# VectorE's copy of outputs moved behind the first of the three one-hots that follow the picks

## The chip, the core and the metric

The kernel runs on one core of one Trainium2 chip. The metric is the device time of one execution in microseconds (us); lower is better. Three runs of the kernel before gave 380.2, 381.7 and 382.96 us; the median is 381.7 us.

## The reference

A recommendation tower. For each of 2048 samples, 26 rows are looked up in 26 embedding tables (128 wide); together with the dense features they make 27 vectors, whose pairwise dot products go, beside the dense features, through three layers:

```python
e = stack([tbl_f[ids[:, f]] for f in range(26)], axis=1)
combined = concatenate([dense[:, None, :], e], axis=1)          # 2048 x 27 x 128
inter = einsum('bfd,bgd->bfg', combined, combined)[:, TRIU_I, TRIU_J]
h = concatenate([dense, inter, dense], axis=1)                  # 2048 x 607
h = maximum(h @ W_top1 + b_top1, 0)                             # 512
h = maximum(h @ W_top2 + b_top2, 0)                             # 256
y = h @ W_top3                                                  # 2048 x 1
```

## The kernel before

**Tiles.** The samples are worked on in 16 tiles of 128; two tiles are a pair (256 samples), and the layers and the output copy go pair by pair. The order of work on every engine is written out by hand; semaphores join the engines.

**Two ways of looking up.** Sixteen tables (all but ten of those with 1000 rows; 18 in the first two tiles) are fetched from HBM: GpSimd (`gather`, L273) issues one indirect DMA for each tile and table, 260 in all, in groups of four into a ring of six places. TensorE turns each group by transposes (`turn`, L293, waits on the group's DMA semaphore), ScalarE copies the result into `xt`. The other ten tables stay in SBUF and are looked up by matmul: VectorE makes for a pair and a table a one-hot of eight chunks 128x256 (`make_hot`, L501: eight tensor_scalar instructions at L510, int16 ids against the row number), and TensorE multiplies it with the table (`look`, L302: 16 matmuls at L311). The one-hots have a ring of two, so the one-hot number n waits for look n-2 (`s_looked`, L508), and look n waits for one-hot n (`s_hot`, L306).

**The main loop.** In tile t (1 to 15) VectorE makes two one-hots; in even tiles from 4 on it does `relu2` of an earlier pair (L530); it flips the Gram matrices of tile t-1 from PSUM to SBUF (`flip`, L521); picks part of the pairs out of them (`pick`, L482, five copies at L494); in even tiles from 4 on it copies the outputs of the pair t/2-2 from PSUM to `y_sb` (`put_y`, L539, one copy 1x256 at L494, which waits for `layer3`, L373); and it makes three more one-hots (L566). In an even tile the one-hots before the flip are those of tables 7 and 8 of the pair, the three behind are that of table 9, and those of tables 0 and 1 of the next pair. In tile 14 only the one of table 9 is left to make.

**TensorE in an even tile** runs: look 5, turn, half a Gram, look 6, turn, `layer2`, half a Gram, look 7, turn, `layer3`, look 8, `turn_pairs(t-2)` (L330; it writes the PSUM bank that holds the outputs, so it waits for `put_y` through `s_y`, L336), turn, look 9, `turn_pairs(t-1)`. Then look 0 of the next pair. SyncE loads the ids of a later pair when the one-hot of table 9 is done (L206), stores the outputs when `put_y` is done, and then loads dense features.

In the profile's rows a transpose of fetched rows is L299, of pairs L340; a look is L311, `layer3` is L377, the output copy is `y_sb<-pmix` at L494.

Of the kernel before, what the change touches and what calls it, by code (L numbers as in the profile page):

```python
# [52 lines left out]
STEP = NHOT // 2  # L53
# [39 lines left out]
def build(nc, dense_t, ids, ids_hot, tables, hot_tables, w1p, w1a, w1b, b1, w2, b2, w3, out):  # L93
    with ExitStack() as ctx:
# [77 lines left out]
        def wait(eng, s, value):  # L172

            if value > 0:
                eng.wait_ge(s, value)
# [22 lines left out]
        def width(b):  # L198

            return P * len(BATCHES[b])  # L200
# [281 lines left out]
        def pick(eng, copy, t, rects, engine):  # L482

            eng.wait_ge(s_flip, HALVES * (t + 1))
            wait(eng, s_pp, t - 1)
            for s, c, r, off in rects:
                last = copy(pairs[:, t % 2, off:off + c * r].rearrange("p (c r) -> p c r", c=c),
                            turned[:, s:s + c, 0:r])
            last.then_inc(s_pick[engine], 1)

        @block.vector
        def _(dve):
            def copy(dst, src):
                return dve.tensor_copy(dst, src)  # L494

            def low_part(n):
                dve.wait_ge(s_high, n + 1)
                dve.tensor_tensor(table_sb[:, n, 1, :, :], stage[:, n % 2, :, :],  # L498
                                  table_sb[:, n, 0, :, :].bitcast(F32), ALU.subtract).then_inc(s_low, 1)

            def make_hot(k, table):  # L501

                at = LOOK_AT[k] + table
                if (k, table) == (0, 0):
                    dve.wait_ge(s_ids_begin, 16)
                elif (k, table) == (0, 2) or k > 0 and table == 0:
                    dve.wait_ge(s_ids_hot[k % 2], 16 * (k // 2 + 1))
                wait(dve, s_looked, at - RING + 1)  # L508
                for v in range(VC):
                    last = dve.tensor_scalar(onehot[:, at % RING, v, :], ids_16[:, k % 2, table, :], row_of[:, v:v + 1],  # L510
                                             None, ALU.is_equal)
                last.then_inc(s_hot, 1)

            def make_hot_until(at, end):

                for n in range(at, min(end, LOOK_AT[-1])):
                    k = [n < a for a in LOOK_AT].index(True) - 1
                    make_hot(k, n - LOOK_AT[k])
                return max(at, min(end, LOOK_AT[-1]))

            def flip(t):  # L521
                if t == 0:
                    dve.wait_ge(s_low, NHOT)
                dve.wait_ge(s_gram, HALVES * (t + 1))
                for s in s_pick:
                    wait(dve, s, t)
                dve.transpose(turned.rearrange("p j (b c) -> p j b c", b=HALVES),  # L527
                              pgram[:, :, 0:BG * NJ].rearrange("p b (c j) -> p j b c", c=BG)).then_inc(s_flip, HALVES)

            def relu2(b):  # L530
                n = width(b)
                dve.wait_ge(s_l2, b + 1)
                wait(dve, s_l3, b)
                for m in range(M2):
                    last = dve.tensor_scalar(h2[:, m, 0:n], pmix[:, m * n:m * n + n], b2_sb[:, m:m + 1], 0.0,  # L535
                                             ALU.add, ALU.max)
                last.then_inc(s_r2, 1)

            def put_y(b):  # L539
                dve.wait_ge(s_l3, b + 1)  # L540
                wait(dve, s_out, 16 * b)
                copy(y_sb[:, 0:width(b)], pmix[0:1, 0:width(b)]).then_inc(s_y, 1)

            dve.memset(xt[:, :, P * NF:ROW], 0.0).then_inc(s_pads, 1)
            for k in range(2):
                dve.memset(pairs[:, k, PAIRS:KP * P], 0.0).then_inc(s_pads, 1)
            dve.wait_ge(s_row_of, 1)

            made = 0
            for n in range(PER_PAIR[0]):  # L550
                made = make_hot_until(made, n + 1)
                low_part(n)
            made = make_hot_until(made, PER_PAIR[0] + RING)
            for n in range(PER_PAIR[0], NHOT):
                low_part(n)
            dve.wait_ge(s_w1ab, 32)
            dve.tensor_tensor(w1_sb[:, KP, :], w1_sb[:, KP, :], w1b_sb, ALU.add).then_inc(s_w1, 1)
            for t in range(1, TILES):
                made = make_hot_until(made, made + 2)
                if t % 2 == 0 and t >= 4:  # L560
                    relu2(t // 2 - 2)
                flip(t - 1)
                pick(dve, copy, t - 1, RECTS[0::2], 0)
                if t % 2 == 0 and t >= 4:
                    put_y(t // 2 - 2)
                made = make_hot_until(made, made + STEP - 2)  # L566
            t = TILES - 1
            pair, one, two = len(BATCHES) - 3, len(BATCHES) - 2, len(BATCHES) - 1
            relu2(pair)
            put_y(pair)  # L570
            flip(t)
            pick(dve, copy, t, RECTS[0::2], 0)
            relu2(one)
            put_y(one)
            dve.wait_ge(s_l3, two)
            for m in range(M2):
                dve.wait_ge(s_l2, two + m + 1)
                dve.tensor_scalar(h2[:, m, 0:P], last_ph2[m], b2_sb[:, m:m + 1], 0.0, ALU.add, ALU.max).then_inc(s_r2, 1)
            put_y(two)
# [154 lines left out]
```

## Time and profile before

| | us |
|---|---|
| median of three runs | 381.7 |
| the profiled execution, device time | 381.18 |
| its span, first to last instruction | 379.4 |
| TensorE matmul busy | 344.7 (91%) |
| TensorE weight load busy | 310.3 (82%) |
| GpSimd busy (260 indirect DMAs) | 271.3 (72%) |
| VectorE busy | 239.9 (63%) |
| ScalarE busy | 130.2 (34%) |

The 1.8 us between span and device time lie around the first and last instruction. Times in rows are microseconds from the span's start. A timeline row is the start, the length, engine, line, operation and tiles, the count merged into the row, and in brackets the idle time of the engine before it and what ended it. "PE" is TensorE's matmuls, "PEld" its weight loads, DVE is VectorE, ACT ScalarE, POOL GpSimd.

### The profile page before, as it was taken

The numbers are of one execution on the slowest core, as the hardware profiler recorded it, in microseconds if no ns is written. First come the engines' busy times: TensorE is split into PE (matmuls) and PEld (weight loads), VectorE is DVE, ScalarE is ACT, GpSimd is POOL, SyncE is SP. The second block draws the span as 40 slices with busy tenths as digits, with TensorE's granted clock in tenths as the row PEclk, the third lists the DMA queues.
The fourth block names the chain that finished last, engine by engine and source line by source line (L and its number), as shares of the span: only waits on it lengthen the run. The fifth ranks groups of instructions, "written<-read, shape, count | busy, mean of one in ns | idle before, by whom it ended". The sixth has DMA issues, their size and how long they took to land.

```text
span 379.4 us, 14013 instructions
## 1 busy us (share of the span) xinstructions
PE 344.7 (91%) x6120; PEld 310.3 (82%) x6120; DVE 239.9 (63%) x761; ACT 130.2 (34%) x287; POOL 271.3 (72%) x267
## 2 busy tenths in 40 slices
PE   1776799799999999989999799999999999998877
PEld 1665698689989998878989799888998989886676
DVE  4999987576659737766558466487475866541111
ACT  2555442333324243333414233143332434142221
POOL 6777777777778777877778777787778877777000
PEclk9999999899999999999999899999999999999999
DMA  6868922421213221132123212231212121212000
GB/s 243 256 182 279 298 66 53 126 59 51 57 50 119 53 57 50 44 127 58 50 59 111 61 52 57 54 116 52 57 52 50 37 59 48 61 42 59 16 3 1
DMA packets 14222, 31.54 MB, mean 83 GB/s; under 512 B 5257, under 2 KB 7058, under 8 KB 14162
## 3 DMA queue, kind: packets, MB, share of 16 engines
q0 software_dynamic: 8320, 17.06, 17.1%
q1 hardware_dynamic: 5842, 13.60, 10.6%
q8 instruction: 48, 0.79, 0.8%
q14 instruction: 12, 0.10, 0.1%
HBM read 30.63 MB, written 0.01 MB: 81 GB/s over the span
## 4 chain that ended last, share of the span: by engine, by line
PE 62%; POOL 24%; issue 9%; DMA 4%; DVE 0%; ACT 0%
PE p_hot L311 26%; POOL emb L279 24%; PE ph L358 12%; PE pgram L325 10%; PE pmix L369 5%; PE p_fetch L299 5%; DMA emb<-tbl,ids_sb 3%; PE pmix L377 1%; PE pmix L340 1%; PE pgram L404 1%; PE p_hot L358 0%; DMA ids_sb<-ids 0%; PE p_hot L394 0%; ACT h L634 0%; DVE y_sb L494 0%
## 5 line engine op out<-in xcount | busy, mean ns | idle before, releaser
L279 POOL DMA_INDIRECT emb<-tbl,ids_sb x260 | 270.5, 1040 | 80.2 <-issue 78.0
L510 DVE TENSOR_SCALAR onehot<-ids,row_of 128x256 fp32r<-128x256 int16 x624 | 191.2, 378 | 74.5 <-PE p_hot L311 70.0
L311 PE MATMUL p_hot<-onehot,table_sb 128*128 128x256 f32 x1248 | 172.8, 293 | 16.0 <-DVE onehot L510 13.7
L311 PEld LDWEIGHTS p_hot<-onehot,table_sb 128*128 128x128 f32 x1248 | 158.0, 195 | 22.7 <-issue 13.4
L584 ACT ACTIVATE xt<-p_hot 128x256 f32<-128x256 f32 x78 | 50.9, 652 | 164.2 <-PE p_hot L311 164.1
L325 PE MATMUL pgram<-xt 128*32 128x26 f32 x4096 | 54.6, 194 | 9.0 <-issue 5.7
L325 PEld LDWEIGHTS pgram<-xt 128*32 128x32 f32 x4096 | 45.4, 109 | 21.1 <-issue 18.3
L584 ACT ACTIVATE xt<-p_fetch 128x512 f32<-128x512 f32 (+1 forms) x66 | 46.3, 702 | 9.1 <-PE p_fetch L299 8.9
L299 PE MATMUL p_fetch<-ident,emb 128*128 128x128 f32 x260 | 39.4, 274 | 6.1 <-DMA emb<-tbl,ids_sb 5.9
L358 PE MATMUL ph<-late,w_sb 128*128 128x256 f32 (+1 forms) x180 | 42.8, 374 | 0.6 <-ACT h L634 0.6
L299 PEld LDWEIGHTS p_fetch<-ident,emb 128*128 128x128 f32 x260 | 30.3, 140 | 9.0 <-DMA emb<-tbl,ids_sb 7.3
L358 PEld LDWEIGHTS ph<-late,w_sb 128*128 128x128 f32 x180 | 32.4, 190 | 4.5 <-issue 0.8
L527 DVE STREAM_TRANSPOSE late<-pgram 128x832 f32<-128x832 f32 x16 | 16.8, 1050 | 24.9 <-issue 18.2
L369 PE MATMUL pmix<-h,w_sb 128*128 128x256 f32 (+1 forms) x128 | 27.5, 367 | 0.0
L369 PEld LDWEIGHTS pmix<-h,w_sb 128*128 128x128 f32 x128 | 22.7, 190 | 2.7
L634 ACT ACTIVATE h<-ph,b_sb 128x256 f32<-128x256 f32 (+1 forms) x30 | 12.4, 464 | 35.4 <-PE ph L358 35.4
L535 DVE TENSOR_SCALAR late<-pmix,b_sb 128x256 f32<-128x256 f32 (+1 forms) x16 | 6.7, 463 | 23.4 <-PE pmix L369 23.4
L358 PE MATMUL ph<-dense_sb,w_sb 128*128 128x256 f32 (+1 forms) x60 | 17.4, 372 | 0.0
L584 ACT ACTIVATE table_sb<-late 128x1024 fp32r<-128x1024 f32 x10 | 10.6, 1060 | 18.0 <-DMA late<-tbl 18.0
L584 ACT ACTIVATE pairs<-late 128x18 f32<-128x18 f32 (+1 forms) x64 | 9.7, 232 | 10.1 <-DVE late L527 10.1
L498 DVE TENSOR_TENSOR table_sb<-late,table_sb 128x1024 fp32r<-128x1024 f32 x10 | 12.5, 1255 | 0.0
L358 PEld LDWEIGHTS ph<-dense_sb,w_sb 128*128 128x128 f32 x60 | 11.2, 190 | 1.4
(47 smaller groups left out, 77.0 us busy)
## 6 DMA issues: line engine op xcount, KB each, us to landing
late<-tbl SPq DMA_DIRECT2D x10, 512.0 KB, 3.6
ids<-ids_hot SPq DMA_DIRECT2D x7, 640.0 KB, 4.2
emb<-tbl,ids_sb POOLq DMA_INDIRECT x260
dense_sb<-dense_t SPq DMA_DIRECT2D x8, 128.0 KB, 4.1
w_sb<-w1p SPq DMA_DIRECT2D x1, 768.0 KB
ids<-ids_hot SPq DMA_DIRECT2D x1, 512.0 KB
w_sb<-w SPq DMA_DIRECT2D x1, 512.0 KB
w_sb<-w1a SPq DMA_DIRECT2D x1, 256.0 KB, 6.8
```

Source lines behind the costliest of these rows:

```text
L279: pool.indirect_dma_start(out=emb[:, i % PLACES, n, :], out_offset=None, in_=tables[f], in_offset=bass.IndirectOffsetOnAxis(ap=ids_sb[:, t ...
L299: last = pe.transpose(p_fetch[:, i % 2, n, :], emb[:, i % PLACES, n, :], ident[:])
L311: last = pe.matmul(p_hot[:, at % 2, 0:WIDE], table_sb[:, table, part, v, :], onehot[:, at % RING, v, :], start=(part == 0 and v == 0), sto ...
L325: last = pe.matmul(pgram[SLOTS * q:SLOTS * q + SLOTS, half, c * NJ:c * NJ + NJ], xt[:, t % XT, first:first + SLOTS], xt[:, t % XT, first + ...
L358: last = pe.matmul(layer1_bank(b, part)[:, at * n:at * n + n], w1_sb[:, c, bass.ts(m, P)], rhs, start=(c == 0), stop=(c == K1 - 1))
L369: last = pe.matmul(pmix[:, m * n:m * n + n], w2_sb[:, c, bass.ts(m, P)], h1[:, c, 0:n], start=(c == 0), stop=(c == K2 - 1))
L498: dve.tensor_tensor(table_sb[:, n, 1, :, :], stage[:, n % 2, :, :], table_sb[:, n, 0, :, :].bitcast(F32), ALU.subtract).then_inc(s_low, 1)
L510: last = dve.tensor_scalar(onehot[:, at % RING, v, :], ids_16[:, k % 2, table, :], row_of[:, v:v + 1], None, ALU.is_equal)
L527: dve.transpose(turned.rearrange("p j (b c) -> p j b c", b=HALVES), pgram[:, :, 0:BG * NJ].rearrange("p b (c j) -> p j b c", c=BG)).then_i ...
L535: last = dve.tensor_scalar(h2[:, m, 0:n], pmix[:, m * n:m * n + n], b2_sb[:, m:m + 1], 0.0, ALU.add, ALU.max)
L584: return act.activation(dst, src, ACT.Copy)
L634: last = act.activation(h1[:, m, 0:n], layer1_bank(b, part)[:, at * n:at * n + n], ACT.Relu, bias=b1_sb[:, m:m + 1])
```

## The change

In every even tile from 4 to 14 the output copy is put behind the first of the one-hots that follow the picks. Nothing is added or removed.

```diff
                 flip(t - 1)
                 pick(dve, copy, t - 1, RECTS[0::2], 0)
+                made = make_hot_until(made, made + 1)
                 if t % 2 == 0 and t >= 4:
                     put_y(t // 2 - 2)
-                made = make_hot_until(made, made + STEP - 2)
+                made = make_hot_until(made, made + STEP - 3)
```

On VectorE, in tile 4 (and alike in tiles 6, 8, 10 and 12), these rows stood behind the picks (40 one-hot instructions are five one-hots, three of this tile and two of the next):

```order
L494 COPY pairs<-late 128x45
L494 COPY pairs<-late 128x63
L494 COPY pairs<-late 128x52
L494 COPY y_sb<-pmix 1x256
L510 TENSOR_SCALAR onehot<-ids,row_of 128x256 x40
L527 STREAM_TRANSPOSE late<-pgram 128x832
```

and now:

```order
L494 COPY pairs<-late 128x45
L494 COPY pairs<-late 128x63
L494 COPY pairs<-late 128x52
L510 TENSOR_SCALAR onehot<-ids,row_of 128x256 x8
L494 COPY y_sb<-pmix 1x256
L510 TENSOR_SCALAR onehot<-ids,row_of 128x256 x32
```

The one-hot of table 9 stands ahead of the output copy, the other four behind it. In tile 14 one one-hot is left, and the difference on VectorE is this:

```order
 L494 COPY pairs<-late 128x63
 L494 COPY pairs<-late 128x52
+L510 TENSOR_SCALAR onehot<-ids,row_of 128x256 x8
 L494 COPY y_sb<-pmix 1x256
-L510 TENSOR_SCALAR onehot<-ids,row_of 128x256 x8
 L527 STREAM_TRANSPOSE late<-pgram 128x832
```

There no one-hot follows the copy any more. In odd tiles, which have no output copy, the order is as before, and so it is on the other engines.

## Rows read from the trace of the kernel before

**Rows 1.** Five stretches between ends of look 7, all engines: length, busy, clock
```profile
113.01:155.92 42.91, 42.46 (x764) 38.40 (x763) 29.04 (x96) 14.69 (x34) 33.46 (x32) 1.00 0.24 68
155.92:200.78 44.86, 42.80 (x764) 38.38 (x763) 28.77 (x96) 14.93 (x35) 34.80 (x34) 1.00 0.23 67
200.78:247.09 46.31, 44.06 (x764) 39.86 (x763) 28.00 (x91) 14.74 (x34) 36.20 (x34) 0.96 0.25 68
247.09:289.94 42.85, 42.38 (x764) 38.38 (x763) 29.41 (x100) 14.61 (x34) 33.46 (x31) 1.00 0.24 68
289.94:333.16 43.22, 42.65 (x764) 38.50 (x763) 28.25 (x94) 14.75 (x35) 33.70 (x32) 1.00 0.19 50
```
**Rows 2.** List of waits, 113 to 333 us: us in total, times, longest
```profile
PEld p_fetch L299 <- DMA emb<-tbl,ids_sb: 4.3, 4, 2.0
```
**Rows 3.** The chain that ended last, two pieces: start, length, what
```profile
157.61 5.14 POOL emb L279
...
201.98 9.03 DMA emb<-tbl,ids_sb
```
**Rows 4.** Timeline of tile 4 around the output copy
```profile
112.36 0.80 DVE L494 COPY pairs<-late 128x9 f32<-128x9 f32 x5
...
113.01 0.64 ACT L584 ACTIVATE xt<-p_hot 128x256 f32<-128x256 f32 x1 [6.29 <-PE p_hot L311]
...
114.40 0.41 DVE L494 COPY y_sb<-pmix 1x256 f32<-1x256 f32 x1 [1.24 <-PE pmix L377]
114.70 5.13 POOL L279 DMA_INDIRECT emb<-tbl,ids_sb  x1 [0.30 <-issue]
114.74 4.27 DVE L510 TENSOR_SCALAR onehot<-ids,row_of 128x256 fp32r<-128x256 int16 x16
116.20 0.36 PEld L340 LDWEIGHTS pmix<-ident,pairs 128*128 128x128 f32 x3
...
116.51 0.66 ACT L584 ACTIVATE xt<-p_hot 128x256 f32<-128x256 f32 x1 [1.85 <-PE p_hot L311]
...
117.03 1.97 PEld L311 LDWEIGHTS p_hot<-onehot,table_sb 128*128 128x128 f32 x16
...
119.25 4.96 DVE L510 TENSOR_SCALAR onehot<-ids,row_of 128x256 fp32r<-128x256 int16 x16 [0.24 <-PE p_hot L311]
119.27 1.98 PEld L311 LDWEIGHTS p_hot<-onehot,table_sb 128*128 128x128 f32 x16
...
120.14 0.94 POOL L279 DMA_INDIRECT emb<-tbl,ids_sb  x1 [0.30 <-issue]
```
**Rows 5.** Line L510, 114.6 to 119.2 and 119.2 to 124.3: ns min/median/max
```profile
L510 DVE TENSOR_SCALAR onehot<-ids,row_of x16: 331/334/335, 114.7 to 118.7; 128x256 fp32r<-128x256 int16 x16
...
L510 DVE TENSOR_SCALAR onehot<-ids,row_of x16: 333/343/548, 119.2 to 123.9; 128x256 fp32r<-128x256 int16 x16
```
**Rows 6.** Timeline of tile 2: one-hots right behind picks
```profile
66.77 2.33 DVE L510 TENSOR_SCALAR onehot<-ids,row_of 128x256 fp32r<-128x256 int16 x8
...
67.23 0.98 POOL L279 DMA_INDIRECT emb<-tbl,ids_sb  x1 [0.30 <-issue]
```
**Rows 7.** Timeline of tiles 10 and 14, single rows
```profile
247.06 0.58 DVE L494 COPY pairs<-late 128x9 f32<-128x9 f32 x5
247.09 0.64 ACT L584 ACTIVATE xt<-p_hot 128x256 f32<-128x256 f32 x1 [6.25 <-PE p_hot L311]
...
248.58 5.33 POOL L279 DMA_INDIRECT emb<-tbl,ids_sb  x1 [0.30 <-issue]
...
250.28 0.36 PEld L340 LDWEIGHTS pmix<-ident,pairs 128*128 128x128 f32 x3
...
334.64 2.54 POOL L279 DMA_INDIRECT emb<-tbl,ids_sb  x1 [0.30 <-issue]
```

## The prediction, made before the changed kernel was run

> **What bounds the kernel now.** I read first the list of waits in the loop, then the stretches, then the chain, and then the timeline around the copy that moves.
>
> Between 113 and 333 us TensorE waits for nothing of VectorE's; its only wait of size is for fetched rows, 4.3 us in four places [rows 2]. The reader should see that the moved copy is not what TensorE waits for, and that gathers are. The five stretches from the end of look 7 in one even tile to the same point in the next do the same work, 764 matmuls each, and take 42.91, 44.86, 46.31, 42.85 and 43.22 us [rows 1]. The smallest, 42.85, is TensorE's own pace (42.38 busy). Over it the five have 0.06 + 2.01 + 3.46 + 0 + 0.37 = 5.90 us. The third also has a granted clock of 0.96 instead of 1.00; I take the dip for a follower of the wait in it, so it is in the 3.46.
>
> Why are gathers late? The chain that ended last goes through GpSimd and its DMAs, with one gather of 5.14 us and a last DMA of 9.03 us in it [rows 3]. A normal gather is 0.94 us with 0.30 us behind it [rows 4], 1.25 from one to the next. A pair of tiles has 32, so 32 x 1.25 = 40.0 us: GpSimd would gain 2.85 us on TensorE in each stretch. But one gather per pair takes 5.13 us, and from it to the next are 120.14 - 114.70 = 5.44 us [rows 4]: 4.2 us too many. 40.0 + 4.2 = 44.2 is more than 42.85, so GpSimd falls back by about 1.3 us per pair until TensorE waits. There are six such gathers, in the even tiles 4 to 14: that of tile 4 took 5.13, that of tile 10 5.33, and the last 2.54 [rows 4, 7].
>
> Each begins beside the output copy. In tile 4 the copy runs at 114.40 for 0.41, then come 16 one-hot instructions without a pause from 114.74 to 119.01, and the gather begun at 114.70 ends at 119.83, after VectorE's next idle moment of 0.24 us; the 16 behind that moment let the gathers through [rows 4]. In the first 16 each instruction takes 331 to 335 ns, in the next 16 up to 548 ns [rows 5]: there VectorE waits a fifth of a us for each gather, here never, the gather waits for all of them. In tile 14 only eight one-hots follow the copy, and the stall is 2.54 [rows 7]. One-hots directly behind picks do not do it: the gather at 67.23 takes 0.98 beside them [rows 6].
>
> **The change, part by part.** Nothing is removed; six copies of 0.41 us and six one-hots change places.
>
> *The one-hot of table 9, now first.* It waits for look 7, over at 113.01, and for VectorE to be done with its picks, at 113.16 [rows 4]. It starts at about 113.1 in place of 114.74 and is done 1.6 us sooner. Look 9, its user, began at 117.03 and did not wait [rows 4]. Gain of its own: 0.
>
> *The output copy, now second.* A run of eight one-hots takes 2.33 us where it is hit once or so by a gather [rows 6]; the run of 16 with gathers takes 4.96, 2.5 for eight [rows 4]. So the copy starts at 113.1 + 2.3 to 2.5 = 115.4 to 115.6 and ends by 115.8 to 116.0. `layer3` was done by 114.40, so it waits for nothing. Who waits for it: the transposes of pairs, at 116.20 [rows 4]: 0.2 to 0.4 us of cover. In tile 10 the picks end at 247.64, 0.55 after look 7, and the transposes are due at 250.28 [rows 7]: copy done at 247.6 + 2.3 + 0.41 = 250.3 to 250.5, up to 0.2 late. Were the cover gone everywhere, a late copy would cost what it is late, six times. SyncE's queue: the load of ids behind the one-hot of table 9 starts 1.6 us sooner, the store behind the copy some 1.4 us later, the load of dense features behind that too; all are for a later pair. 0.
>
> *The one-hot of the next pair's table 0.* It waits for look 8, over at 116.51 [rows 4], as before. But VectorE is now done with the copy at 116.0 and idle for about half a us (in tile 10, where look 8 should end 3.5 us after look 7 as here, at 250.6, for 0.1 to 0.3). So the copy is no longer followed without a pause by one-hots. It ends at 116.51 + 2.3 to 2.6 = 118.8 to 119.1; look 0 needs it at 119.27 [rows 4]. The cover is thin, 0.2 us, where it was 0.26; I charge 0.05 us a pair.
>
> *The stall.* What I cannot see in this trace is a copy followed by a pause. Bound above: the stall stays as it is, 0 gained. Bound below: it goes, and GpSimd runs at 40.0 us a pair. Between them, a stall over the eight one-hots behind the copy alone, as in tile 14: 2.54 - 0.94 = 1.6 us, and a pair is 41.6, still under 42.85. Both of the latter free TensorE of the whole wait: its worst, 3.46 us in the third stretch, comes when three stalls lie behind, and these give back 3 x 2.6 = 7.8 us even if only partly gone. I take the rows that are nearest: a pause of 0.24 us ended the stall, so one of 0.5 in front of the run should not let it begin.
>
> The sum: -5.9 for the excess of the five stretches, +0.2 for tile 10's copy, +0.2 for thin covers: -5.5. Against the profiled execution's 381.18: 375.7. The median is 0.5 above that execution, so I put 376.0.
>
> The Trainium skill, page "SBUF — State Buffer", section "Who interferes with whom", says that VectorE in a 2-port mode and GpSimd lock each other out of a shared pair of ports, and that whoever issues first holds it "for the whole instruction". That a gather and the one-hots exclude each other agrees with rows 5. But by that rule a gather would wait for one instruction of a third of a us, and here it waits over 16. That gives the first rival.
>
> **The rivals.**
>
> *The stall is in the one-hots, not in the copy.* The gather competes with one-hot instructions wherever they stand; their number is the same, so a gather per pair is held as before, and GpSimd stays at 44.2 us a pair: 381.2, no change. For it: the gather is in fact held by one-hots. Against it: runs of one-hots behind idle time or picks let gathers through [rows 4, 6]. By the page's rule just named this would be the outcome. Chance 0.14.
>
> *The stall goes, but the covers do not hold.* Gathers now hit the one-hot of table 9 and that of table 0, each by about 0.2 us a time [rows 5]. If both make TensorE wait 0.3 us in each pair, 5 x 0.6 = 3 us come back: 378.7. For it: covers of 0.2 to 0.4. Against: a 0.2 us hit is already in my 2.3 to 2.6. Chance 0.11, about half of it within 1%.
>
> *Slower: the copy holds up the transposes of pairs, and gathers gain nothing.* The point from which it decides is a copy that ends more than 3.19 us after look 7 (116.20 - 113.01). It needs a run of eight that takes over 2.8 us. If it is 0.5 late in all six tiles and the stall stays, 6 x 0.5 = 3.0: 384.2. Against: late TensorE is less in need of gathers, which gives some back; and no run of eight in these rows takes 2.8. Chance 0.04.
>
> *More than all of it.* Were TensorE's pace also better than 42.85, say 0.3 a pair through gathers that are always there: 374.3. Chance 0.03. My forecast has the other 0.68, with its own range 375.0 to 377.5 (the excess back in full or but for 1.5 us, and half a us for the median).
>
> **How the numbers follow.** A measurement of this kernel can tell about 1%, 3.8 us, from no change. Faster by over 1% (below 377.9): 0.68 + 0.03 + half of the second rival make 0.76, of which 0.04 may be lost to the scatter of the runs of before: 0.72. Slower: 0.04. Within 1%: 0.24. The range goes from the best case, 374.3, up to the second rival's end, 379.4, which leaves out the first and the third rival, 0.18.
>
> **What would show it.** Right: no gather of over 2 us between 110 and 340 us; between 113 and 333 us TensorE waits for fetched rows under 1 us; the five stretches between 42.8 and 43.3 each; the last gather ends near 330 instead of 352; the granted clock at 1.00 in the third stretch. A pause of VectorE between `y_sb` and the next one-hot. Wrong: gathers of 4 to 5 us somewhere else in the pair; TensorE's transposes at L340 or look 0 held by VectorE; or gathers early and the stretches no shorter, which would mean that the excess was not theirs.

## The result and the profile after

| | before | after |
|---|---|---|
| median of 34 runs each, us | 380.58 | 377.30 |
| lowest to highest | 377.55 to 384.52 | 374.37 to 380.51 |
| profiled execution, us | 381.18 | 376.65 |
| its span | 379.4 | 374.9 |
| GpSimd busy | 271.3 | 249.2 |

The ratio of the means is 0.9921, with a 95% interval of 0.9900 to 0.9942: 0.8% faster. That is inside the range of the prediction, but a little over half of the gain it named, and in the class "within 1%", to which it gave only 0.24.

The five stretches from the end of look 7 of tile 4 to that of tile 14, in the changed kernel (length, then busy times and counts of TensorE matmul, weight load, VectorE, ScalarE, GpSimd, granted clock, DMA share, GB/s), answer to [rows 1]:

```profile
113.41:156.26 42.85, 42.39 (x764) 38.52 (x763) 28.71 (x94) 14.60 (x34) 32.44 (x35) 1.00 0.26 73
156.26:199.36 43.10, 42.60 (x764) 38.60 (x763) 29.23 (x97) 14.61 (x35) 32.49 (x35) 1.00 0.26 72
199.36:242.49 43.13, 42.59 (x764) 38.57 (x763) 29.14 (x94) 14.59 (x34) 32.77 (x35) 1.00 0.27 74
242.49:285.46 42.97, 42.50 (x764) 38.38 (x763) 29.78 (x98) 14.59 (x34) 32.31 (x36) 1.00 0.27 73
285.46:328.36 42.90, 42.49 (x764) 38.47 (x763) 29.43 (x95) 14.58 (x35) 32.54 (x35) 1.00 0.21 54
```

Their sum is 214.95 us, against 220.15 of [rows 1]. The 5.2 us are more than the 4.5 of the spans; 0.4 was lost ahead of tile 4 (look 7 ends at 113.41 instead of 113.01) and 0.3 behind tile 14. In the list of waits from 113 to 333 us the row of [rows 2] has no answer: TensorE never waits for fetched rows there.

The timeline of tile 4, which answers to [rows 4]:

```profile
113.41 0.64 ACT L585 ACTIVATE xt<-p_hot 128x256 f32<-128x256 f32 x1 [6.30 <-PE p_hot L311]
113.41 2.33 DVE L510 TENSOR_SCALAR onehot<-ids,row_of 128x256 fp32r<-128x256 int16 x8
...
114.69 1.97 PEld L311 LDWEIGHTS p_hot<-onehot,table_sb 128*128 128x128 f32 x16 [0.44 <-issue]
...
115.15 0.94 POOL L279 DMA_INDIRECT emb<-tbl,ids_sb  x1 [0.30 <-issue]
115.66 0.40 DVE L494 COPY y_sb<-pmix 1x256 f32<-1x256 f32 x1
...
116.39 0.94 POOL L279 DMA_INDIRECT emb<-tbl,ids_sb  x1 [0.30 <-issue]
...
116.61 0.36 PEld L340 LDWEIGHTS pmix<-ident,pairs 128*128 128x128 f32 x3
...
116.98 7.49 DVE L510 TENSOR_SCALAR onehot<-ids,row_of 128x256 fp32r<-128x256 int16 x24 [0.92 <-PE p_hot L311]
...
117.36 1.97 PEld L311 LDWEIGHTS p_hot<-onehot,table_sb 128*128 128x128 f32 x16
...
119.60 1.98 PEld L311 LDWEIGHTS p_hot<-onehot,table_sb 128*128 128x128 f32 x16
```

The one-hot of table 9 starts with look 7's end, the copy is over at 116.06 and the transposes of pairs begin at 116.61, unheld; VectorE then pauses 0.92 us, and gather follows gather at 1.25 us. The three rows at L311 are looks 8, 9 and 0: look 9 starts 2.67 us after look 8, and look 0 of the next pair 2.24 us after look 9. No gather after 100 us takes over 1.1 us, and the last one ends at 330.3 instead of 352.2:

```profile
329.38 0.94 POOL L279 DMA_INDIRECT emb<-tbl,ids_sb  x1 [0.30 <-issue]
```

### The profile page after: what moved, and what is told of

Read it like the earlier page. It is cut to its first block, busy times and chain, and to the rows that moved or that the text cites. A ratio compares the mean times of both kernels' runs of the same rounds, so it can differ in the third digit from the quotient of the medians.

```text
span 374.9 us, 14013 instructions
## 1 busy us (share of the span) xinstructions
PE 342.8 (91%) x6120; PEld 309.1 (82%) x6120; DVE 243.1 (65%) x761; ACT 129.5 (35%) x287; POOL 249.2 (66%) x267
## 4 chain that ended last, share of the span: by engine, by line
PE 75%; POOL 15%; issue 7%; DMA 2%; DVE 0%; ACT 0%
PE p_hot L311 31%; POOL emb L279 15%; PE ph L358 14%; PE pgram L325 12%; PE pmix L369 7%; PE p_fetch L299 6%; PE pmix L377 2%; PE pmix L340 1%; DMA emb<-tbl,ids_sb 1%; PE pgram L404 1%; DMA ids_sb<-ids 1%; PE p_hot L358 0%; PE p_hot L394 0%; ACT h L635 0%; DVE y_sb L494 0%
## 5 line engine op out<-in xcount | busy, mean ns | idle before, releaser
L279 POOL DMA_INDIRECT emb<-tbl,ids_sb x260 | 248.4, 955 | 80.5 <-issue 78.0
L510 DVE TENSOR_SCALAR onehot<-ids,row_of 128x256 fp32r<-128x256 int16 x624 | 195.4, 385 | 73.7 <-PE p_hot L311 68.3
L311 PE MATMUL p_hot<-onehot,table_sb 128*128 128x256 f32 x1248 | 171.8, 291 | 16.1 <-DVE onehot L510 11.6
L311 PEld LDWEIGHTS p_hot<-onehot,table_sb 128*128 128x128 f32 x1248 | 156.8, 194 | 22.9 <-issue 12.2
L325 PE MATMUL pgram<-xt 128*32 128x26 f32 x4096 | 55.4, 194 | 10.1 <-issue 6.9
L358 PE MATMUL ph<-late,w_sb 128*128 128x256 f32 (+1 forms) x180 | 42.8, 374 | 0.6 <-ACT h L635 0.6
```

What stands on the lines that cost most here:

```text
L279: pool.indirect_dma_start(out=emb[:, i % PLACES, n, :], out_offset=None, in_=tables[f], in_offset=bass.IndirectOffsetOnAxis(ap=ids_sb[:, t ...
L311: last = pe.matmul(p_hot[:, at % 2, 0:WIDE], table_sb[:, table, part, v, :], onehot[:, at % RING, v, :], start=(part == 0 and v == 0), sto ...
L325: last = pe.matmul(pgram[SLOTS * q:SLOTS * q + SLOTS, half, c * NJ:c * NJ + NJ], xt[:, t % XT, first:first + SLOTS], xt[:, t % XT, first + ...
L358: last = pe.matmul(layer1_bank(b, part)[:, at * n:at * n + n], w1_sb[:, c, bass.ts(m, P)], rhs, start=(c == 0), stop=(c == K1 - 1))
```

## The experiments

In what follows "hold" is a gather of 2.5 to 5.4 us that waits through a run of one-hots. Each ratio is against runs of the kernel before made beside the run: a median of 380.67 us for the fewer gathers, the added copies in the order of before, the copy on ScalarE and the copy behind two one-hots; 380.62 us for the timed wide copy and for the added copies in the changed kernel.

### Was the profiled execution of before typical?

Two more profiles of the kernel before, and one more of the changed kernel; no edit.

> The kernel before, unchanged, a second profiled execution. It asks whether the excess of 5.90 us over TensorE's own pace in the five stretches from 113 to 333 us was typical. If it is a property of the kernel, six gathers of 2.5 to 5.4 us stand again beside the output copies and the excess is 5 to 6 us. If the profiled execution was an unlucky one, the six long gathers stand there but the excess is 3 to 4 us, and dips of the granted clock come elsewhere or not at all.

> The kernel before, unchanged, a third profile. The first had 5.90 us over 42.85 in the five stretches, the second 1.4. If the excess hangs on how far GpSimd is ahead when tile 4 begins, it is large where look 7 of tile 4 ends early (113.0 in the first, 116.2 in the second) and small where it ends late.

> The changed kernel, unchanged, a second profile. No gather over 1.2 us after 100 us, the five stretches 42.8 to 43.2 us each (sum 214.5 to 215.5), last gather near 330 us; what differs from the first profile is the part before tile 4 and the clock's dips.

The stretches of the third profile of the kernel before:

```profile
111.84:156.75 44.91, 42.91 (x764) 38.45 (x763) 28.81 (x95) 14.90 (x34) 34.85 (x34) 1.00 0.24 67
156.75:200.55 43.80, 42.98 (x764) 38.62 (x763) 29.01 (x95) 14.56 (x35) 33.14 (x36) 1.00 0.26 73
200.55:244.31 43.76, 43.15 (x764) 38.65 (x763) 28.66 (x94) 14.56 (x34) 33.69 (x34) 1.00 0.26 72
244.31:286.91 42.60, 42.10 (x764) 38.28 (x763) 29.27 (x98) 14.62 (x34) 33.15 (x32) 1.00 0.25 68
286.91:329.90 42.99, 42.52 (x764) 38.50 (x763) 28.55 (x95) 14.58 (x34) 33.54 (x32) 1.00 0.19 50
```

| profile | time | look 7 of tile 4 ends | sum of five stretches | over 5 x 42.85 |
|---|---|---|---|---|
| before, first | 381.18 | 113.01 | 220.15 | 5.90 |
| before, second | 382.24 | 116.22 | 215.63 | 1.38 |
| before, third | 380.01 | 111.84 | 218.06 | 3.81 |
| after, first | 376.65 | 113.41 | 214.95 | 0.70 |
| after, second | 377.86 | 112.18 | 215.20 | 0.95 |

The excess is not a property of the kernel: 5.90, 1.38, 3.81, mean 3.70. About 1.5 of the 5.90 is the stretch at half clock in the third window of [rows 1], where the same 764 matmuls are busy for 44.06 us instead of about 42.5; neither of the other two profiles has a granted clock under 1.00 in the five stretches. In the second profile TensorE came to tile 4 over 3 us later, so gathers had a lead and hardly anything waited in the loop, although six holds stood there (one of them 2.8 us instead of 5). The third came earliest and by my expectation should have had the most; it had less than the first, because in tile 6 no hold came at all and in tile 8 one of 2.8. Just those two stretches are 43.8 us long, with no wait for rows: a first sign that a missing hold costs something too. And the last four stretches of the second profile, each behind a hold and with 0.2 us of waiting for rows in all, take 42.82, 42.87, 43.01 and 43.19 us, where the changed kernel has 42.85 to 43.16: a hold that makes no gather late costs TensorE nothing that can be seen. Tile 6 of the third profile:

```profile
158.14 0.41 DVE L494 COPY y_sb<-pmix 1x256 f32<-1x256 f32 x1 [1.48 <-PE pmix L377]
158.48 3.64 DVE L510 TENSOR_SCALAR onehot<-ids,row_of 128x256 fp32r<-128x256 int16 x12
159.04 0.94 POOL L279 DMA_INDIRECT emb<-tbl,ids_sb  x1 [0.30 <-issue]
...
160.99 1.13 PEld L311 LDWEIGHTS p_hot<-onehot,table_sb 128*128 128x128 f32 x9 [0.26 <-ACT xt L584]
```

The second profile of the changed kernel was as expected: stretches of 43.05, 43.16, 43.12, 43.01 and 42.86 us, no hold. The means of the two kernels differ by 217.95 - 215.08 = 2.9 us, close to the 3.3 between the medians, though three and two profiles that differ by 4.5 and 0.3 us among themselves can't carry more than that.

### Does the time come from late gathers?

```diff
+def skipped(i, n):
+    t = GROUPS[i][0]
+    return t >= 4 and i == FIRST[t + 1] - 1 and n >= 2
...
                 for n, slot in enumerate(slots):
+                    if skipped(i, n):
+                        continue
```

> The order of the kernel before; from tile 4 on two of the 16 gathers of each tile are left out (their places keep rows of an earlier tile), so this leaves part of the lookups out. The long gathers stay, but GpSimd needs only 28 x 1.25 + 4.2 = 39.2 us a pair. If a long gather costs only by making gathers late: TensorE waits for no rows after 120 us, the stretches fall to 42.9, time 3 to 6 us under before, though the one-hots and the copy stand as before. If the change gained by the earlier one-hot of table 9 or by anything on VectorE itself: no gain, time within 1 us of before.

Measured 377.19 us, ratio 0.9903 (0.9871 to 0.9936): the whole gain of the change, with VectorE's order of before. The holds stand there in all of tiles 4 to 12:

```profile
118.60 4.94 POOL L289 DMA_INDIRECT emb<-tbl,ids_sb  x1 [0.30 <-issue]
```

and TensorE waits for no rows from 113 to 333 us; GpSimd waits for TensorE instead, 9.9 us. That agrees with a hold that costs only by making gathers late. But the last three stretches, with 28 gathers in each, take 42.21, 42.40 and 42.36 us, and the half us under 42.85 comes from elsewhere: the half of a Gram ahead of look 7 takes 1.29 us in each of these three, and 1.67 to 1.98 us in every other stretch of every run. In tile 10, here and in the kernel before:

```profile
242.47 1.29 PE L335 MATMUL pgram<-xt 128*32 128x26 f32 x128
```
```profile
243.15 1.78 PE L325 MATMUL pgram<-xt 128*32 128x26 f32 x128
```

No one-hot and no wait for another engine is in it; why fewer gathers shorten it stays open. So this run can't say how much of its 3.5 us comes from gathers that are no longer late.

More holds instead. In odd tiles from 3 on, a copy of the output copy's form ahead of the one-hots:

```diff
                     put_y(t // 2 - 2)
+                if t % 2 == 1 and t >= 3:
+                    copy(scratch[:], pgram[0:1, 0, 0:WIDE])
```

> The order of the kernel before, and in odd tiles from 3 on one more copy of the same form as the output copy (1x256 from PSUM, of data that nobody uses, 0.41 us) between the picks and the one-hots. If such a copy starts the hold: seven more gathers of about 2.5 us, each 1.6 too long; a pair of tiles takes GpSimd 44.2 + 1.6 = 45.8 us where TensorE needs 42.85, so the five stretches of 113 to 333 us come near 45.8 each, and the time is 6 to 10 us above before. If the copy is harmless and only the even tiles' place matters: no new long gathers, time within 1 us of before.

386.71 us, ratio 1.0193 (1.0129 to 1.0257): 6.0 us slower by the medians. Six of the added copies have one-hots behind them; four started a hold. In these four a gather began 0.21 to 0.32 us ahead of the first one-hot; in the other two (tiles 3 and 5) the next gather began 0.67 and 0.58 us behind it, and none was held. These two also had a first one-hot that began 0.11 and 0.03 us later after its copy than the 0.34 us of the others, so the two can't be parted here. One of the four:

```profile
175.35 0.41 DVE L495 COPY scratch<-pgram 1x256 f32<-1x256 f32 x1
175.44 2.54 POOL L280 DMA_INDIRECT emb<-tbl,ids_sb  x1 [0.30 <-issue]
...
175.69 2.17 DVE L511 TENSOR_SCALAR onehot<-ids,row_of 128x256 fp32r<-128x256 int16 x8
```

The direction and the size were as expected, the stretches were not: 42.86, 43.29, 43.67, 43.89, 46.84, so the loss piles up late, when the lead of the gathers is used up.

### What starts a hold?

> The order of the kernel before, with a drain of VectorE right behind each output copy, so that the first one-hot starts only when the copy is done. Theory 1 (no pause between copy and one-hots): the pause, even a short one of 0.1 to 0.3 us, ends the hold; no gather over 1.2 us after 100 us, time about 3 us under before. Rival (the one-hots of this place hold GpSimd, whatever is in front of them): six gathers of 2.5 to 5.4 us as before, time unchanged or up to 1 us more.

> The order of the kernel before, with one more small VectorE copy, 128x64 from SBUF to SBUF, between the output copy and the one-hots, without a pause. Theory 1a (what counts is that the last instruction ahead of the one-hots reads PSUM; picks, which read SBUF, never started a hold): no gather over 1.2 us after 100 us, time about 3 us under before. Theory 1b (any output copy in an unbroken run keeps GpSimd out until VectorE is idle): six gathers of 2.7 to 5.6 us, time unchanged or 0.5 us more.

> The order of the kernel before; the output copy reads and writes all 128 partitions instead of one (the store still takes partition 0). Theory 1 (a copy from PSUM, with no pause before the one-hots behind it, starts the hold on GpSimd): the six gathers stay at 2.5 to 5.4 us, time within 1% of before. Theory 2 (the copy's single partition does it): no gather over 1.2 us after 100 us, and the time falls by about 3 us as with the change.

The three edits, each in the order of before:

```diff
                     put_y(t // 2 - 2)
+                    dve.drain()
```
```diff
                     put_y(t // 2 - 2)
+                    copy(scratch[:, 1, :], ident[:, 0:64])
```
```diff
-                copy(y_sb[:, 0:width(b)], pmix[0:1, 0:width(b)]).then_inc(s_y, 1)
+                copy(y_sb[:, 0:width(b)], pmix[:, 0:width(b)]).then_inc(s_y, 1)
```

(For the third, `y_sb` is also declared with 128 partitions, and the store reads the first.)

With the drain, the timeline of tile 4:

```profile
114.80 0.41 DVE L494 COPY y_sb<-pmix 1x256 f32<-1x256 f32 x1 [1.47 <-PE pmix L377]
115.31 9.08 DVE L510 TENSOR_SCALAR onehot<-ids,row_of 128x256 fp32r<-128x256 int16 x29
115.84 0.94 POOL L279 DMA_INDIRECT emb<-tbl,ids_sb  x1 [0.31 <-issue]
...
117.79 1.96 PEld L311 LDWEIGHTS p_hot<-onehot,table_sb 128*128 128x128 f32 x16 [0.40 <-ACT xt L585]
117.82 2.14 PE L311 MATMUL p_hot<-onehot,table_sb 128*128 128x256 f32 x16 [0.19 <-DVE onehot L510]
```

With a copy over 128 partitions from SBUF in between and no pause:

```profile
113.31 0.41 DVE L495 COPY y_sb<-pmix 1x256 f32<-1x256 f32 x1 [1.50 <-PE pmix L378]
113.65 0.24 DVE L495 COPY scratch<-ident 128x64 f32<-128x64 f32 x1
113.75 4.27 DVE L511 TENSOR_SCALAR onehot<-ids,row_of 128x256 fp32r<-128x256 int16 x16
114.19 4.65 POOL L280 DMA_INDIRECT emb<-tbl,ids_sb  x1 [0.30 <-issue]
```

In tile 14 of the runs with the drain and with the wide copy no gather is left, so these have five output copies that count. Holds: with the drain none of five, with the small copy six of six (in tile 12 only a later gather, 4.5 us into the run), with the wide copy none of five.

Was there a gather at the right moment to be held? In all runs with the one-partition copy and no pause, 34 gathers were held at the head of a run; each began between 0.55 us before and 0.45 us behind the first one-hot. In seven places none was held there, and in six of them no gather began in that span; in the third profile of before, tile 6 (0.56 us behind) and tile 8 (0.52) are two of these. With the wide copy a gather began in the span in eight of ten places (two profiles), with the drain in three of five, and behind the pause of the changed kernel in five of ten; none was held. So chance timing does not explain what these runs lack.

So it takes a copy of one partition (a copy from PSUM of the same 256 columns over 128 partitions did nothing), and an unbroken run behind it (a pause of 0.1 us ends it; another instruction in between doesn't). Theory 1 was right on the pause and wrong on what the copy must be; theory 2 and theory 1b held. The times were one run each beside a single 378.13 us of before: 381.77, 381.30 and 379.17 us. The first and the third lacked every hold and were not faster (one run can't tell more: those of before spread over 377.6 to 384.5). That was not what I had expected, and the next run asks why.

### Is it enough that the hold goes?

The wide copy again, timed.

> The order of the kernel before with the output copy over all 128 partitions, once more, now timed. Its single profile showed no long gather and stretches of 43.5 to 43.8 us. Theory A (only the hold on GpSimd costs): time of the change, 377 to 378, ratio 0.992. Theory B (without the hold, gathers hit the one-hot of table 9, which in this order starts only behind the copy and was 0.12 us ahead of look 9; 0.6 us a pair): the gain is mostly eaten, 379 to 380, ratio 0.995 to 1.0, and the change's order is needed beside the missing hold.

381.3 us, ratio 1.0005 (0.9973 to 1.0037): no gain at all. That is theory B, and a little more loss than it had (379 to 380). No gather over 1.1 us after 100 us, the last one done at 330.9, and yet the stretches take 43.22, 43.69, 44.43, 43.80 and 43.74. The timeline of tile 4 shows where:

```profile
114.40 1.97 PEld L311 LDWEIGHTS p_hot<-onehot,table_sb 128*128 128x128 f32 x16 [0.44 <-issue]
...
114.51 0.42 DVE L494 COPY y_sb<-pmix 128x256 f32<-128x256 f32 x1 [1.46 <-PE pmix L377]
114.85 10.06 DVE L510 TENSOR_SCALAR onehot<-ids,row_of 128x256 fp32r<-128x256 int16 x32
114.85 0.95 POOL L279 DMA_INDIRECT emb<-tbl,ids_sb  x1 [0.30 <-issue]
...
117.54 1.96 PEld L311 LDWEIGHTS p_hot<-onehot,table_sb 128*128 128x128 f32 x16 [0.44 <-ACT xt L584]
117.57 2.14 PE L311 MATMUL p_hot<-onehot,table_sb 128*128 128x256 f32 x16 [0.23 <-DVE onehot L510]
...
120.03 1.97 PEld L311 LDWEIGHTS p_hot<-onehot,table_sb 128*128 128x128 f32 x16 [0.23 <-issue]
```

The run of one-hots that took 4.27 us for 16 while it kept the gather out [rows 4] is now hit by each gather (32 in 10.06 us, 5.03 for 16), and two looks wait for their one-hots in every pair. Look 9 starts 2.96 to 3.14 us after look 8, against 2.67 in the changed kernel; look 0 of the next pair starts 2.50 us after look 9, against 2.24 to 2.27. Over the five pairs that is 3.3 us. (The weight-load row of look 9 puts its wait down to ScalarE, whose copy was done long before; the matmul row names the one-hot.) In the kernel before, look 8 begins at

```profile
114.29 1.97 PEld L311 LDWEIGHTS p_hot<-onehot,table_sb 128*128 128x128 f32 x16 [0.44 <-issue]
```

and look 9 at 117.03 [rows 4], 2.74 us later: 0.06 or 0.07 late in every pair with a hold. In the order of before the hold kept these one-hots that close to their time and made gathers late; without it they are late and the gathers aren't. The two are worth about the same. Only with the one-hot of table 9 started 1.5 to 1.7 us earlier, as the change has it, is the end of the hold a gain.

### Who may do the copy, and how late may it be?

The copy on ScalarE, behind its picks:

```diff
-                if t % 2 == 0 and t >= 4:
-                    put_y(t // 2 - 2)
                 made = make_hot_until(made, made + STEP - 2)
...
                     pick(act, copy, t - 1, RECTS[1::2], 1)
+                    if t >= 4:
+                        put_y(t // 2 - 2)
```

> The output copy of the even tiles 4 to 14 is done by ScalarE behind its picks instead of by VectorE; VectorE's one-hots run on without it. If the hold hangs on VectorE's copy: no gather over 1.2 us after 100 us, VectorE 2.4 us less busy, the one-hot of table 9 at look 7's end as with the change, time that of the change or up to 1 us less (377 against 380.6 of before). If ScalarE's queue becomes the wait (its copy of look 7's rows and its picks are ahead, 0.5 us of copy behind them), look 9 or the transposes wait for it and part of the gain is lost: 378 to 380.

377.31 us, ratio 0.9915 (0.9883 to 0.9947), no hold, one-hot of table 9 at look 7's end, stretches of 42.73 to 43.17: the same as the change, not measurably better. The copy there takes ScalarE 0.36 us and holds nothing up:

```profile
114.19 0.36 ACT L582 ACTIVATE y_sb<-pmix 1x256 f32<-1x256 f32 x1
```

One one-hot further back, against the changed kernel:

```diff
-                made = make_hot_until(made, made + 1)
+                made = make_hot_until(made, made + 2)
                 if t % 2 == 0 and t >= 4:
                     put_y(t // 2 - 2)
-                made = make_hot_until(made, made + STEP - 3)
+                made = make_hot_until(made, made + STEP - 4)
```

> The output copy stands behind two one-hots instead of one. The copy then ends near 119.5 us in tile 4 where TensorE's transposes of pairs want it at 116.6, so if the cover that the prediction named is real, TensorE waits 2 to 3 us in each of five pairs (tile 14 has one one-hot only) and the time is 8 to 14 us above the changed kernel, although no gather is held. If the transposes are not bound to the copy in practice, the time is that of the change.

398.74 us, ratio 1.0491 (1.0443 to 1.0538), 21 us above the change; more than expected. The list of waits, 113 to 350 us, has the new wait (us in total, times, longest), and the first of its five stretches shows the rest:

```profile
PE pmix L340 <- DVE y_sb L494: 15.4, 5, 3.1
```
```profile
113.21:160.85 47.64, 44.09 (x764) 39.93 (x763) 29.15 (x96) 14.84 (x35) 36.06 (x39) 0.96 0.26 71
```

3.1 us of wait a pair, and the granted clock at 0.96 in four of the five stretches: in tile 4 the look behind the wait takes 3.67 us instead of 2.15, at a granted clock of 0.52 from 120.4 to 123.9 us. The cover that the prediction gave the copy is real, and one one-hot is all that fits into it.

The changed kernel with an added copy in odd tiles:

```diff
+                if t % 2 == 1 and t >= 3:
+                    copy(scratch[:], pgram[0:1, 0, 0:WIDE])
                 made = make_hot_until(made, made + STEP - 3)
```

> The changed kernel with one more copy 1x256 from PSUM (of data nobody uses) between picks and one-hots of odd tiles from 3 on. It brings back holds of about 2.5 us, one in a pair at most: GpSimd 40.0 + 1.6 = 41.6 us a pair, under TensorE's 42.9. If a hold costs only when GpSimd's time for a pair goes above TensorE's: ratio to before as the change, 0.990 to 0.996, where the same copy in the order of before cost 6 us. If each hold costs by itself: 3 us or more above the change.

My edit put the added copy behind the first of the three one-hots, not in front of them as the expectation says. There VectorE pauses about 3 us after it, and no hold came (no gather over 1.1 us after 100 us). 376.87 us, ratio 0.9886 (0.9837 to 0.9935), as the change. So it doesn't answer whether GpSimd can afford a hold; it adds six one-partition copies with a pause behind them and no hold to the five of the changed kernel.

## Why the prediction was right or wrong

- **What bounds the kernel.** Right: gathers that a hold makes late. The changed kernel has no hold and TensorE no wait for rows in the loop, and the second profile of before shows holds that make no gather late and cost nothing. Leaving gathers out gave the same gain, but part of that came by another way.
- **The stall goes with a pause behind the copy.** Right, with 0.92 us of pause in tile 4 where I had half a us; a drain's 0.1 us is enough. That the copy's single partition is what starts it was not in the prediction. The rival that the one-hots hold the gather wherever they stand fell: one-hots behind a wide copy let gathers through. The rival of covers that do not hold is not what the changed kernel does, but it is what the wide copy does in the order of before, at 0.5 to 0.7 us a pair, where the rival had 0.6.
- **The output copy's cover.** Right. It ended 2.65 us after look 7 in tile 4 (I had 2.8 to 3.0), and in tile 10 0.1 us before the transposes, not late; of the 0.2 us charged for it nothing was spent. With one more one-hot in front, TensorE waits 3.1 us.
- **The sum.** The mis-sized term is "-5.9 for the excess of the five stretches". It was the excess of one execution, with a dip of the clock in it that came once in the three; over three it is 3.70 in the mean (5.90, 1.38, 3.81). And the changed kernel keeps 0.70 and 0.95 of excess over 42.85, where the sum had 0.4. That is no matter of covers, which cost at most 0.03 us a pair at look 0 and nothing at look 9; 42.85 was the shortest of five stretches, and the other differences lie in places where TensorE waits for no one-hot. With these the sum is -3.70 + 0.83 = -2.9 in place of -5.5; the medians say -3.3. Most of the chance should have stood at "within 1%", which had 0.24.
- **The time of 376.0.** That it came within 1.3 us is in part luck: the gain was 2.4 us too large, and the median of before that it started from, 381.7 of three runs, was 1.1 above the 380.58 of 34.
- **"Gain of its own: 0"** for the earlier one-hot of table 9. This step failed. The prediction read that look 9 "did not wait", from a start at 117.03 that has no wait in its row. But that start is 0.12 us after the one-hot's last instruction ended, and the looks of the wide copy, which do wait, start 0.11 to 0.12 us after theirs as well: look 9 was released by its one-hot, with no cover at all. It lost only 0.06 us because the hold kept gathers off the one-hot's run. Without the hold it is late in each pair, and the wide copy, which is the prediction's mechanism without the move, gains nothing (1.0005). The change needs the move of the one-hot as much as the end of the hold.
- **TensorE's own pace, 42.85 us.** It is no floor: one stretch of the third profile of before took 42.60 and the run with fewer gathers 42.2. Both differences lie where TensorE waits for no one-hot, so it is a size that varies by some tenths of a us for reasons that these runs leave open.
- **What would show it.** Last gather near 330: 330.3. Clock at 1.00 in the third stretch: yes. Stretches between 42.8 and 43.3: yes, in both profiles. No wait for rows: yes.

## What to carry to other kernels

A wait read from one profile is one draw: where two queues run at nearly the same pace (44.2 and 42.85 us a pair here), the lead that they happen to have decides how much waits, and two or three profiles should stand behind such a term. When one engine is kept out by another, ask what the engine that keeps it out gains by that, because the end of the hold takes this away. A start without a wait in its row is not yet a start with slack: compare its distance from the end of what releases it with the same distance where there is a wait (0.12 us in both, here). And a filler operation can go in front of a wait only if its own user's slack covers the whole of what is put ahead of it: one one-hot did, two cost 21 us.

## What the runs showed of the hardware

- A VectorE copy of one partition, followed without a pause by tensor_scalar instructions from SBUF to SBUF, kept an indirect DMA of GpSimd waiting until VectorE's next idle moment: 17 of 18 output copies in three profiles of before, with gathers of 2.5 to 5.4 us. In two of the 17 the first gathers got through and a later one was held, for 2.8 us. The same copy over 128 partitions: 0 of 10 in two profiles, with a gather begun in the span in which the others were held in 8 of the 10. The Trainium skill, page "SBUF — State Buffer", section "Who interferes with whom", has a VectorE instruction in a 2-port mode and GpSimd exclude each other for the length of one instruction. No run shows that these one-hots run in such a mode; a wait over 16 instructions (each 331 to 335 ns, [rows 5]) is longer than that, and why the one-partition copy brings it about stays open. The one of the 18 that held nothing had its next gather begin 0.56 us behind the first one-hot, later than any that was held at the head of a run (at most 0.45).
- Outside such a run the exclusion goes the other way: each gather delays one tensor_scalar by about 0.2 us (548 against 343 ns, [rows 5]), 0.8 us on 16 of them. In the order of before without the hold, that is what makes looks 9 and 0 late.
